# Residual kept in one buffer, layernorm transposes moved to another PSUM bank, and a new order of work on three engines, in a fused vision block

**Profile.** The page is one execution under the profiler, slowest core; times in us unless marked ns, Lnnn a source line. Parts: engine busy times, 40 slices in busy tenths (PEclk is TensorE's granted clock), DMA queues, the critical chain, the costliest instruction groups (busy, mean ns, idle before and its releaser), DMA issues.

```text
span 341.7 us, 8125 instructions
## 1 busy us (share of the span) xinstructions
PE 294.5 (86%) x3060; PEld 238.2 (70%) x3060; DVE 263.7 (77%) x626; ACT 164.8 (48%) x276; POOL 222.2 (65%) x278
## 2 busy tenths in 40 slices
PE   6799988999999999989899899899999999535552
PEld 3677776798798789769688687787887776323331
DVE  2267599698698688697787886986986956679995
ACT  5337761644752763563655556547616633034420
POOL 8364857667858857957867777677577465225561
PEclk9699989989989899999999999999999999955555
DMA  7621030030020030020110200200000000001114
GB/s 243 210 56 37 3 81 3 0 82 2 3 82 2 0 82 3 8 76 2 42 40 2 66 16 3 82 2 3 0 4 2 2 0 2 3 0 51 55 53 124
DMA packets 7887, 13.03 MB, mean 38 GB/s; under 512 B 1309, under 2 KB 4138, under 8 KB 7850
## 3 DMA queue, kind: packets, MB, share of 16 engines
q1 hardware_dynamic: 7850, 12.53, 12.9%
HBM read 10.10 MB, written 2.42 MB: 37 GB/s over the span
## 4 chain that ended last, share of the span: by engine, by line
PE 67%; DVE 12%; issue 7%; POOL 6%; ACT 3%; DMA 3%; SPq 1%; POOLq 0%; DVEq 0%; ACTq 0%
PE bank L353 13%; PE scores L460 10%; PE scores L490 7%; PE scores L453 6%; PE bank L423 6%; PE scores L495 5%; PE bank L474 5%; PE bank L384 4%; PE bank L395 4%; POOL y_fp L865 4%; DMA row_pos_sb<-row_pos 3%; DVE row_max L955 3%; DVE weighted L995 2%; ACT probs_high L671 2%; PE bank L503 2%
## 5 line engine op out<-in xcount | busy, mean ns | idle before, releaser
L826 POOL TENSOR_TENSOR probs_low<-probs,probs_high 111x888 f16<-111x888 f32 (+1 forms) x44 | 80.5, 1841 | 7.8 <-ACT probs_high L671 7.8
L671 ACT ACTIVATE probs<-scores 111x888 f32<-111x888 f32 (+1 forms) x44 | 39.1, 889 | 16.9 <-PE scores L460 16.7
L955 DVE TENSOR_REDUCE row_max<-scores 111x8 f32<-111x888 f32 (+1 forms) x44 | 45.0, 1044 | 0.1
L811 POOL TENSOR_TENSOR q_low<-q_full,q_high 128x444 fp32r<-128x444 f32 x22 | 26.4, 1202 | 28.3 <-DVE q_high L942 28.3
L353 PE MATMUL bank<-w_tok_high,x_high 128*111 128x256 f32 (+1 forms) x126 | 37.4, 297 | 2.2 <-DVE tok L914 2.2
L671 ACT ACTIVATE probs_high<-scores 111x888 f16<-111x888 f32 (+1 forms) x44 | 39.1, 888 | 0.0
L787 POOL TENSOR_TENSOR var_eps<-mean_var,eps_col 111x1 f32<-111x1 f32 (+1 forms) x44 | 8.7, 197 | 46.8 <-DVE mean_var L976 24.5
L804 POOL TENSOR_TENSOR x_low<-x_sb,x_high 128x666 fp32r<-128x666 f32 (+1 forms) x22 | 35.8, 1628 | 1.6 <-ACT x_high L614 1.5
L353 PE MATMUL bank<-w_tok_low,x_high 128*111 128x256 f32 (+1 forms) x126 | 35.8, 285 | 0.0
L353 PE MATMUL bank<-w_tok_high,x_low 128*111 128x256 f32 (+1 forms) x126 | 35.7, 283 | 0.0
L995 DVE TENSOR_REDUCE weighted<-bank 111x68 f32<-111x204 f32 (+1 forms) x88 | 27.4, 362 | 4.3 <-PE bank L384 4.2
(11 more groups left out here) (143 smaller groups left out, 857.4 us busy)
## 6 DMA issues: line engine op xcount, KB each, us to landing
x_sb<-x_groups SPq DMA_DIRECT2D x22, 333.0 KB, 3.0
out<-h SPq DMA_DIRECT2D x10, 192.0 KB
w_tok_sb<-w_tok SPq DMA_DIRECT2D x2, 384.0 KB, 4.3
out<-h SPq DMA_DIRECT2D x10, 30.0 KB
w_q_sb<-w_q SPq DMA_DIRECT2D x1, 256.0 KB, 4.7
w_k_sb<-w_k SPq DMA_DIRECT2D x1, 256.0 KB, 8.4
w_v_sb<-w_v SPq DMA_DIRECT2D x1, 256.0 KB, 8.8
w_ffn_sb<-w_ffn SPq DMA_DIRECT2D x1, 256.0 KB, 7.2
```

What stands on the lines that cost most here:

```text
L671: ins = act.activation(dst[:, :, 0:n].rearrange("p (j s) t -> p j s t", j=2), scores[b][0:n, :, 0:4 * ROWS].rearrange("p j (s t) -> p j s ...
L826: pool.tensor_tensor(slots_of(probs_low, b, n), probs[0:n, part, 0:n], slots_of(probs_high, b, n), ALU.subtract).then_inc(probs_low_ready, 1)
L955: dve.tensor_reduce(row_max[0:n, b * 8:(b + 1) * 8].rearrange("p (j s) -> p j s", j=2), scores[b][0:n, :, 0:4 * ROWS].rearrange("p j (s t) ...
```

**Old kernel.**

| | before |
|---|---|
| median of 3 runs | 345.2 us (344.67 to 348.42) |
| profiled execution: time, span | 343.51 us, 341.7 us |
| mean granted TensorE clock | 0.905 of full speed |
| PE busy | 294.5 us, 86% |
| DVE busy | 263.7 us, 77% |
| POOL busy | 222.2 us, 65% |
| ACT busy | 164.8 us, 48% |
| chain that ended last | PE 67%, DVE 12%, issue 7%, POOL 6%, ACT 3%, DMA 3% |

**Task.**

```python
y = einsum('npd,ed->npe', patches, W) + b + pos        # 64 x 36 x 768 -> 256
h = concatenate([cls_tok, y], axis=1)                   # 64 x 37 x 256
n = layernorm(h)
q, k, v = n @ W_query.T / 16, n @ W_key.T / 16, n @ W_value.T / 16
weight = softmax(where(causal, q @ k.T / 4, -inf))      # 16 heads
h = h + (weight @ v) @ W_proj / 16
n2 = layernorm(h)
x_scale = min(448 / max(abs(n2)), 448)                  # over the whole batch
h = h + bfloat16(fp8(n2 * x_scale) @ fp8(W_ffn * w_scale).T * unscale + bias)
```

**Change tried.**

- `tok` is gone. The token sum, the statistics and the layernorms read and write the group's row of `h` in place, and the two copies from `tok` to `h` for each group go.
- The layernorm transposes on PE write bank 1 (the queries' bank) and not bank 0 (shared with the attention output); they come after the plain scores of both halves, not between them. ACT does one layernorm after each half's exponentials, where it did both after the first half's.
- ACT copies the plain queries first, then the turned attention, then the scaled queries, and rounds the scaled queries to `q_high` itself (DVE did). DVE makes the parity keys ahead of the split ones, and the plain scores wait only for the plain queries and the parity keys.
- POOL does the low parts of the probabilities ahead of both halves of the low queries.
- In even steps DVE takes the first half's maxima ahead of the rest of the values, and the low layernorm after the second half's maxima. In odd steps the low attention comes ahead of the second statistics and the keys.
- The division by the sums is a scalar_tensor_tensor (times 1.0, times the inverse) and no longer a tensor_tensor.

The declarations of semaphores are left out of the diff.

```diff
-        tok = [sb(f"tok{k}", [ROWS, DIM]) for k in range(3)]
...
+        def h_of(g):
+
+            return h[0:rows_of(g), g:g + 1, :].rearrange("p g d -> p (g d)")
+
+        def both_halves(psum):
+
+            return psum[:, 0:2 * HALVES * ROWS].rearrange("p (c e t) -> p c e t", c=2, e=2)
+
         def runs(i, lead):
...
         def _(pe):
             def turn_layernorms(g):
 
-                wait(pe, attn_low_ready, g - 2)
+                wait(pe, h2_added, g - 2)
                 pe.wait_ge(ln_ready, g + 2)
                 for e in range(2):
                     n = rows_of(g + e)
                     for c in range(HALVES):
                         at = (c * 2 + e) * 112
-                        mm = pe.transpose(bank[0][:, at:at + n], ln[e][0:n, c * 128:(c + 1) * 128], ident_sb[0:n, 0:n])
+                        mm = pe.transpose(bank[1][:, at:at + n], ln[e][0:n, c * 128:(c + 1) * 128], ident_sb[0:n, 0:n])
                 mm.then_inc(t1_done, 2)
...
                     if b == 0:
                         pe.wait_ge(v_copied, groups(g + 2))
                     else:
-                        pe.wait_ge(ln_low_ready, groups(g + 3))
+                        wait(pe, attn_low_ready, g)
                     for s in range(8):
...
                 project(g, w_k_high, w_k_low, 2, k_done, part)
 
             def queries(g):
-                wait(pe, h2_added, g - 2)
+                pe.wait_ge(ln_low_ready, groups(g + 2))
                 project(g, w_q_high, w_q_low, 1, q_done, None)
...
             def plain_scores(g, p):
 
                 n = rows_of(g)
-                pe.wait_ge(q_copied, g + 1)
-                pe.wait_ge(k_copied, g + 1)
+                pe.wait_ge(q_plain_ready, g + 1)
+                pe.wait_ge(k_parity_ready, g + 1)
                 for b in range(2):
-                    if b == 1 and p == 1 and runs(g, 1):
-                        turn_layernorms(g + 1)
                     if b == 1 and isinstance(g, int) and g == 1:
                         keep_busy(bank[1], AWAIT_EXP)
                     wait(pe, exp_done, 2 * g - 1 + b)
...
                                            q_plain[r:r + 32, half, p, 0:n], k_parity[r:r + 32, p, half, :, :],
                                            start=False, stop=(half == 1), skip_group_check=True)
                     mm.then_inc(scores_done, 1)
+                if p == 1 and runs(g, 1):
+                    turn_layernorms(g + 1)
 
             def keep_busy(out_bank, count):
...
                 n = rows_of(g)
                 act.wait_ge(ln_shift_ready, g + 1)
                 wait(act, t1_done, g if p == 0 else g - 1)
-                act.activation(ln[p][0:n, :], tok[p][0:n, :], ACT.Identity, bias=shift[p][0:n, 0:1],
+                act.activation(ln[p][0:n, :], h_of(g), ACT.Identity, bias=shift[p][0:n, 0:1],
                                scale=rstd[p][0:n, 0:1]).then_inc(ln_ready, 1)
...
-                src = bank[0][:, 0:448].rearrange("p (c e t) -> p c e t", c=2, e=2)[:, :, :, 0:ROWS]
+                src = bank[1][:, 0:448].rearrange("p (c e t) -> p c e t", c=2, e=2)[:, :, :, 0:ROWS]
                 act.activation(ln_high[:, :, :, :], src, ACT.Copy).then_inc(ln_high_ready, 2)
 
             def copy_queries(g):
 
                 act.wait_ge(q_done, groups(g + 2))
                 wait(act, scores_done, 2 * g)
+                act.activation(q_plain[:, :, :, :], both_halves(bank[1]), ACT.Copy).then_inc(q_plain_ready, 2)
+
+            def scale_queries(g):
+
                 wait(act, q_low_ready, g)
-                src = bank[1][:, 0:2 * HALVES * ROWS].rearrange("p (c e t) -> p c e t", c=2, e=2)
-                act.activation(q_plain[:, :, :, :], src, ACT.Copy)
                 for e in range(2):
-                    ins = act.activation(q_full[:, :, :, e, :].rearrange("p g c t -> p c g t"), src, ACT.Copy,
+                    ins = act.activation(q_full[:, :, :, e, :].rearrange("p g c t -> p c g t"), both_halves(bank[1]), ACT.Copy,
                                          scale=parity_sb[:, e:e + 1])
                 ins.then_inc(q_copied, 2)
+
+            def round_queries(g, pair):
+
+                act.wait_ge(q_copied, groups(g + 2))
+                wait(act, shifted_done, 2 * g - 4)
+                act.activation(q_high[pair][:, :, :, :, :], q_full[:, :, :, :, :], ACT.Copy).then_inc(q_high_ready, 2)
 
             def round_values(g, p):
...
                         ins = act.activation(dst[:, :, 0:n].rearrange("p (j s) t -> p j s t", j=2),
                                              scores[b][0:n, :, 0:4 * ROWS].rearrange("p j (s t) -> p j s t", s=4)[:, :, :, 0:n], ACT.Exp)
                     ins.then_inc(exp_done, 1)
-                    if b == 0 and g % 2 == 0:
-                        pair_layernorms(g + 2)
-
-            def pair_layernorms(g):
-                for e in range(2):
-                    if g + e < GROUPS:
-                        layernorm(g + e, e)
+                    if g % 2 == 0 and g + 2 + b < GROUPS:
+                        layernorm(g + 2 + b, b)
 
             def step(i, q):
...
                     copy_queries(i + 1)
                 if runs(i, -1):
                     copy_attn_t(i - 1)
+                if p == 1 and runs(i, 1):
+                    scale_queries(i + 1)
                 if runs(i, 0):
                     exponentials(i)
                 elif isinstance(i, int) and i == -2:
-                    pair_layernorms(0)
+                    layernorm(0, 0)
+                    layernorm(1, 1)
                 if runs(i, 1):
                     round_values(i + 1, 1 - p)
                 if p == 0 and runs(i, 2):
                     copy_layernorms(i + 2)
+                if p == 1 and runs(i, 1):
+                    round_queries(i + 1, (q + 1) % 4 // 2)
                 if runs(i, 1):
                     middle_values(i + 1, 1 - p)
...
                     low_patches(i + 4, p)
                 if p == 1 and runs(i, -2):
                     inverse_deviation(i - 2, SECOND, aggr2_done, eps2_added, rstd2_ready)
+                if runs(i, 0):
+                    low_probs(i)
                 if p == 1 and runs(i, 1):
                     low_queries(i + 1, (q + 1) % 4 // 2, 0)
-                if runs(i, 0):
-                    low_probs(i)
                 if p == 0 and runs(i, 4):
                     low_patches(i + 4, p)
...
             def low_layernorms(g):
 
                 dve.wait_ge(ln_high_ready, groups(g + 2))
-                src = bank[0][:, 0:448].rearrange("p (c e t) -> p c e t", c=2, e=2)[:, :, :, 0:ROWS]
+                src = bank[1][:, 0:448].rearrange("p (c e t) -> p c e t", c=2, e=2)[:, :, :, 0:ROWS]
                 dve.tensor_tensor(ln_low[:, :, :, :], src, ln_high[:, :, :, :].bitcast(F32),
                                   ALU.subtract).then_inc(ln_low_ready, 2)
...
 
                 n = rows_of(g)
                 dve.wait_ge(tok_done, g + 1)
-                wait(dve, ln_ready, g - 1)
-                dve.tensor_tensor(tok[g % 2][0:n, :], bank[2][0:n, 0:DIM], row_add_sb[0:n, :], ALU.add).then_inc(h_added, 1)
+                dve.tensor_tensor(h_of(g), bank[2][0:n, 0:DIM], row_add_sb[0:n, :], ALU.add).then_inc(h_added, 1)
 
             def token_statistics(g):
                 n, k = rows_of(g), g % 2
-                dve.wait_ge(row_add_ready, 1)
                 dve.wait_ge(h_added, g + 1)
-                dve.bn_stats(stats[k][0:n, :], tok[k][0:n, :]).then_inc(stats_done, 1)
-                dve.tensor_copy(h[0:n, bass.ds(g, 1), :].rearrange("p g d -> p (g d)"), tok[k][0:n, :]).then_inc(h_kept, 1)
+                wait(dve, ln_ready, g - 1)
+                dve.bn_stats(stats[k][0:n, :], h_of(g)).then_inc(stats_done, 1)
                 dve.wait_ge(stats_done, g + 1)
                 dve.bn_aggr(mean_var[k][0:n, :], stats[k][0:n, :]).then_inc(aggr_done, 1)
...
                 dve.wait_ge(k_done, groups(g + 2))
                 wait(dve, scores_done, 2 * g)
                 wait(dve, shifted_done, 2 * g - 4)
-                src = bank[2][:, 0:2 * HALVES * ROWS].rearrange("p (c e t) -> p c e t", c=2, e=2)
+                src = both_halves(bank[2])
+                for e in range(2):
+                    ins = dve.tensor_scalar(k_parity[:, :, :, e, :].rearrange("p g c t -> p c g t"), src,
+                                            parity_sb[:, e:e + 1], None, ALU.mult)
+                ins.then_inc(k_parity_ready, 2)
                 dve.tensor_copy(k_high[pair][:, :, :, :], src).then_inc(k_high_ready, 2)
-                for e in range(2):
-                    dve.tensor_scalar(k_parity[:, :, :, e, :].rearrange("p g c t -> p c g t"), src,
-                                      parity_sb[:, e:e + 1], None, ALU.mult)
                 dve.wait_ge(k_high_ready, groups(g + 2))
                 dve.tensor_tensor(k_low[pair][:, :, :, :], src, k_high[pair][:, :, :, :].bitcast(F32), ALU.subtract).then_inc(k_copied, 2)
-
```

(54 more changed lines are left out.)

**Predicted.** TensorE was taken to bound the first pass. Of 9.7 us of waits about 8 go, another 1.5 us outside 60 to 280 us, some 1.5 us come back: 345.2 - 8 = 337.2 us, range 332.5 to 342.5 us.

**Effect.** Change in run time: -1.5%.

Each kernel was run 20 times. The ratio of after to before is 0.9849 (95% interval 0.9817 to 0.9881): the change makes the kernel 1.5% faster, about 5.2 us of 345.7 us. Predicted were 8 us (337.2 us, range 332.5 to 342.5); 345.7 x 0.9849 gives 340.5 us.

A forecast was written before the change was run, and what follows sets the result against it.

The forecast's parts named there:

- TensorE as the bound, two waits to remove: First pass: TensorE bounds it; two waits, 4.9 us for exponentials and 4.8 us for divided attention, make most idle time.
- The wait for the exponentials goes: Second half's exponentials, 60 to 280 us: they end earlier by one layernorm and its wait; TensorE's wait was 4.9 us.
- The new form of the division escapes GpSimd and VectorE's order brings it earlier: VectorE: division stays near 0.45 us, not 1.32 us in one step; sums for the attention start about 1 us earlier.
- The sum: Whole kernel: about 8 us and another 1.5 us removed, some 1.5 us come back; net 8 us, none in second pass.
- The first: TensorE's waits between 60 and 280 us: about 8 of 9.7 us are removed.
- the 1.5 us that were to come back: Transposes on TensorE now end just before the keys need their rounded copy, which costs some 1.5 us.
- The second term: Before 60 us and after 280 us, where the same steps run: another 1.5 us removed.
- The path to a slower end: ScalarE becomes a link in the chain, half a microsecond more in each of 22 steps: 350 us; chance of slower 0.06.

The follow-up runs named there:

- run 20: Not a follow-up run: part of "Each kernel was run 20 times", the count of executions of the kernels before and after; ratio of after to before 0.9849.
- the filled kernel: Kernel after with three matmuls of zeroes added between the halves of the plain scores in each even step: 0.9842 (0.9768 to 0.9916) of before, median 339.4 us.

**Why the prediction was right in direction and its gain too large.**

**The main cause.** ScalarE used to do two layernorms between the two halves of the exponentials, and TensorE waited for the second half; now it does one behind each half, and TensorE turns them behind the scores. With only this order (ScalarE's layernorms and TensorE's transposes) put back into the kernel after, the time went to 0.9997 (0.9933 to 1.0061) of before, against 0.9849 (0.9817 to 0.9881) with it. The interval leaves room for up to 2 us from all other parts together, and the trace points to some: at full clock a period took 24.28 us before, 23.44 us after, and 23.97 us with the order put back, so that 0.53 of the 0.84 us went with this order and 0.31 us stayed, from other parts. From which of them (the copies that are gone, the parity keys first, GpSimd's order) no run shows. The two halves of this order, ScalarE's and TensorE's, were not run apart.

**TensorE as the bound, two waits to remove: right.** In a period at full clock TensorE's busy time is the same before and after (22.61 and 22.60 us), and its idle time went from 1.69 to 0.90 us. All of the period's gain, 24.28 to 23.44 us, is idle time.

**The wait for the exponentials goes: right.** The forecast was that the second half's exponentials come earlier by a layernorm and the wait ahead of it. They began 1.1 us sooner in the period (137.40 against 138.52 us), and 4.9 us of waits between 60 and 280 us became nothing that PE's waits list.

**The new form of the division escapes GpSimd and VectorE's order brings it earlier: wrong.** The division was to stay near 0.45 us in its new form. It took 1.58 us beside GpSimd's patch subtraction where the old form had taken 1.32 us, and with the old form put back 1.56 us in the same place, for the same time of the kernel (0.9869 of before). VectorE's order of the maxima put back changed nothing either (0.9857): the division started later and ended, as before, 0.3 us behind the subtraction. What brought the division earlier in the kernel after was the first cause again: with the exponentials done sooner GpSimd no longer waits 0.5 us between its two subtractions for the probabilities, so the patch subtraction that holds the division ends 0.7 us sooner (at 145.23 against 145.92 us, with both periods begun at 132.8 us). With GpSimd's patch subtraction moved behind the low probabilities, out of the division's way, the division took 0.42 us in every group, so it is this subtraction that holds it; but that order brought another conflict and made the kernel 13% slower. TensorE's wait for the division fell from 1.1 to 0.7 us in a period at full clock, not to nothing; with the order of the exponentials put back it was 1.1 us again. (The totals between 60 and 280 us, 4.8, 2.0 and 7.9 us, also depend on how many periods ran at full clock.) The Trainium skill, "SBUF — State Buffer", "Who interferes with whom", states the rule behind this: a VectorE instruction with two inputs in SBUF contends with a GpSimd instruction that reads SBUF. The traces agree; both forms of the division read two tensors in SBUF, and beside GpSimd's subtraction they took 1.58 and 1.56 us where they take 0.42 us free of it.

**The sum, 8 us for 5.2 measured: its terms were too large.** The first took away 8 of the 9.7 us of waits, as if the wait for the division went too; in fact a period at full clock kept 0.90 of its 1.69 us of idle time. With the 1.5 us that were to come back this made 6.5 us between 60 and 280 us. The kernel after with the clock held by added matmuls of zeroes gained 5.7 us there over the kernel before, counted from division to division: nothing in the first period, 0.73 to 0.85 us in each of five, 0.50 to 0.60 us in three. The second term took 1.5 us more outside this stretch, and that nearly all failed: near 50 us VectorE quantizes the weights once, for 7.2 us, and the kernel after, which got there 1.4 us ahead, waits 2.9 us for the result behind it and is only 0.5 us ahead at 60 us; the filled kernel was 0.7 us behind there. Behind the last patches the kernel after gains nothing and loses 0.2 us. In all the filled kernel reached the last division 4.8 us sooner than the kernel before, near the 5.2 us measured.

**The clock: a term that the sum had not, and a heavy one.** TensorE's clock falls from 2.4 to 1.2 GHz, mostly for 3.4 us at a time. In the kernel before that cost nothing: a period with such a fall took 24.2 to 24.3 us, one without 24.3 us, as the fall lay where TensorE then waited for VectorE. In the kernel after the wait is shorter, and a period with one fall takes 24.1 to 24.5 us where one without takes 23.44 us, so that at most 0.2 us of the gain is left of 0.84; one fall of 10.2 us made a period 27.8 us. From the division near 60 us to the last one the profiled execution of the kernel after (mean clock 0.884) took 236.1 us, that of the kernel before (0.905) 233.3 us, and the kernel after with the clock held 227.8 us. So with this many falls the kernel after was slower in this stretch than the kernel before, and without them 5.5 us faster. The times go the same way. The three executions of the kernel after at a mean clock of 0.92 or more took 337.7 to 338.9 us, mean 338.2; five at 0.887 to 0.906 took 339.5 to 342.7 us; twelve at 0.884 to 0.891 took 344.4 to 347.3 us. The kernel before at 0.92 or more, five executions run beside the experiments, took 342.1 to 345.5 us, mean 344.1. So where the clock holds the change is worth about 6 us, still not 8, and where it falls most it is worth about nothing: the median of all 20 executions went down by 1.2 us only. That it is the falls that lengthen these twelve is seen in the one of them that was traced, and not shown for the others.

**Where the falls come from: supported, not settled.** In the traces of both kernels each fall of 3.4 us behind 64 us begins in the same place of the period, between the end of the second half's plain scores and the first key projections, behind matmuls of 32 rows, transposes and weighted values of 51 columns. The one of 10.2 us begins among the shifted scores, behind a wait of 0.98 us for the division. With three matmuls of zeroes between the halves of the plain scores the clock did not fall between 64 and 294 us, the period stayed 23.4 us, and all four executions were at a mean clock of 0.917 to 0.924 and took 338.5 to 340.1 us. In the kernel before the same three left falls in another place, at the end of the shifted scores. Why some periods have a fall and others, with the same instructions, have none, the runs do not show. The Trainium skill, "TensorE: Matmul & The Clock Gate", "HAM oscillation — how this bites in real kernels", tells of a clock that falls when TensorE waits long for data. The trace agrees in one place: the fall of 6.8 us in the kernel after begins at 55.8 us, in the wait of 2.9 us for the values. But it also fell, at 93.3 us, after TensorE had been busy 1.89 us of the 2 us ahead of it, and no wait of TensorE between 60 and 280 us was over 1.0 us.

**The path to a slower end: did not come.** It was that ScalarE becomes a link in the chain and adds half a microsecond to each step. ScalarE now scales the queries behind the turned attention and rounds them itself, and still waits up to 0.9 us for the shifted scores; the exponentials are not late. The late transposes, which were to cost 1.5 us in all, cost TensorE 0.3 us before the keys in each of nine periods of the filled kernel, 2.3 us between 60 and 280 us.

**What to carry to other kernels.**

When an engine is busy 95% and more, price a removed wait per period and ask what ends the idle time once it is gone, and which periods (the first, with one-off work, and the last) will not have the gain; a clock that falls where the engine waits anyway is free, and costs once the wait is gone. Here the 12 of 20 executions at the lowest clock kept almost none of the gain, while all four executions with a few matmuls of zeroes in the light stretch kept it whole. Where VectorE and GpSimd both read SBUF, an instruction can end with the other engine's and not by its own length, so look for what the other runs at that moment before changing its form or moving it. An order on one engine can set waits of three others: put parts back one by one before crediting any of them.

**What the runs showed of the hardware.**

- VectorE can be held by more than one GpSimd instruction. A tensor_scalar of 0.41 us from SBUF to SBUF took 5.90 us while GpSimd ran its subtractions back to back, and ended behind the fourth; the kernel with that order was 13% slower. The Trainium skill, "SBUF — State Buffer", "Who interferes with whom", has, of GpSimd and a VectorE instruction that uses both port pairs, whoever is second fully blocked until the first is done; here the second did not get in between the next ones either.
- A scalar_tensor_tensor beside GpSimd is held like a tensor_tensor: 1.58 and 1.56 us for 0.42 us of work.
- With three more matmuls of zeroes in each period of the kernel after, TensorE's clock held for 230 us (64 to 294 us of the span) and the period stayed 23.4 us.
- Without these matmuls its clock fell for 3.4, 6.8 and 10.2 us at a time. A fall of 3.4 us cost nothing of a 24.3 us period in the kernel before, where TensorE then waited for VectorE, and 0.7 us or more in the kernel after, where it waited less.
